# Weights of a time-warping walk: their side differences formed by the matrix engine during the walk back

**Profile.** The page is one execution under the profiler, slowest core; times in us unless marked ns, Lnnn a source line. Parts: engine busy times, 40 slices in busy tenths (PEclk is TensorE's granted clock), DMA queues, the critical chain, the costliest instruction groups (busy, mean ns, idle before and its releaser), DMA issues.

```text
span 285.3 us, 4190 instructions
## 1 busy us (share of the span) xinstructions
PE 230.8 (81%) x1284; PEld 139.5 (49%) x1284; DVE 190.0 (67%) x923; ACT 145.8 (51%) x301; POOL 34.7 (12%) x35
## 2 busy tenths in 40 slices
PE   7899977988777579300059999999999899999995
PEld 7566645444342246200039984533444685555554
DVE  7599899999999978888887966931222815211124
ACT  6776857658656473000022847885556374444330
POOL 7699940000010000000000000000000000000000
PEclk9999999799999999855559999999999999999999
DMA  5999708000000017000000000000000000430001
GB/s 150 241 224 236 183 6 288 1 1 2 0 1 1 0 37 260 1 0 0 1 0 3 2 2 0 0 0 2 0 0 0 3 1 0 147 113 2 0 0 32
DMA packets 19204, 13.86 MB, mean 49 GB/s; under 512 B 1893, under 2 KB 17006, under 8 KB 19182
## 3 DMA queue, kind: packets, MB, share of 16 engines
q1 hardware_dynamic: 19182, 13.60, 17.4%
HBM read 13.35 MB, written 0.24 MB: 48 GB/s over the span
## 4 chain that ended last, share of the span: by engine, by line
PE 52%; DVE 38%; issue 4%; SPq 2%; DMA 2%; ACT 1%; DVEq 0%; ACTq 0%
DVE region_w L1249 10%; PE ps L1060 7%; PE ps L1070 7%; DVE xsq_s L1286 7%; PE ps L949 5%; PE ps L960 5%; DVE xsq_s L1278 5%; PE ps L880 4%; DVE xsq_s L1277 4%; PE ps L754 3%; DVE region_w L1241 3%; PE ps L740 3%; DVE region_x L1244 3%; PE ps L765 2%; DVE region_x L1233 2%
## 5 line engine op out<-in xcount | busy, mean ns | idle before, releaser
L706 ACT ACTIVATE region_x<-ps,b_t 128x448 f32<-128x448 f32 x32 | 19.8, 634 | 21.5 <-PE ps L1060 19.2
L479 POOL TENSOR_TENSOR region_x<-ctx_n 100x1280 f32<-100x1280 f32 x12 | 27.9, 2322 | 4.7 <-DVE bb_n L1189 3.3
L869 PE MATMUL ps<-keys_x,ones 128*100 128x344 f32 x4 | 2.6, 802 | 29.6 <-ACT keys_x L624 29.6
L673 ACT ACTIVATE region_x<-ps,d_inv 128x512 f32<-128x512 f32 x32 | 19.4, 688 | 13.3 <-PE ps L949 13.3
L1428 DVE SCALAR_TENSOR_TENSOR region_d<-ps,b_t,region_d 128x448 f32<-128x448 f32 x7 | 4.8, 684 | 28.0 <-PE ps L1070 27.9
L1249 DVE TENSOR_TENSOR_SCAN region_w<-region_x,region_w 128x100 f32<-128x100 f32 x50 | 21.3, 426 | 2.5
L1060 PE MATMUL ps<-xt_s,region_x 128*128 128x448 f32 x56 | 22.3, 541 | 0.0
L1286 DVE CUSTOM_DVE_ANT_0 xsq_s<-xsq_s,region_x 128x101 f32<-128x101 f32 x70 | 18.6, 265 | 5.6 <-ACT region_x L590 1.7
L1070 PE MATMUL ps<-region_x,region_w 128*128 128x448 f32 x56 | 22.2, 539 | 0.0
L577 ACT ACTIVATE region_x<-region_x,tiny 128x500 bf16<-128x500 bf16 (+2 forms) x15 | 10.2, 683 | 22.2 <-DVE region_x L1233 22.2
L1196 DVE TENSOR_REDUCE aa_n<-region_x 100x10 f32<-100x1280 f32 x12 | 17.8, 1485 | 5.0 <-POOL region_x L479 5.0
(11 more groups left out here) (206 smaller groups left out, 490.0 us busy)
## 6 DMA issues: line engine op xcount, KB each, us to landing
ctx_n<-in_ctx_dram SPq DMA_DIRECT2D x24, 240.0 KB
region_x<-in_L_ffn_W_dram SPq DMA_DIRECT2D x1, 2048.0 KB, 9.1
region_d<-wt_rows SPq DMA_DIRECT2D x8, 224.0 KB, 5.5
w_s<-in_L_ffn_w_dram SPq DMA_DIRECT2D x2, 256.0 KB, 4.5
ctx_n<-in_ctx_dram SPq DMA_DIRECT2D x24, 10.0 KB
se_n<-n_L_ffn_slot_embeds_dram SPq DMA_DIRECT2D x1, 256.0 KB, 4.6
x_s<-in_x_dram SPq DMA_DIRECT2D x2, 112.0 KB
out_dram<-x_s SPq DMA_DIRECT2D x4, 56.0 KB
```

The lines of the kernel that those rows point to most:

```text
L479: g.tensor_tensor(squares[0:N, u % 2, :, :, :], rows, rows, ALU.mult).then_inc(sq_up, 1)
L673: a.activation(h_s[:, n % NHR, :], bank(H_BANKS[n % 4]), ACT.Gelu, scale=d_inv[:, k, 2 * t + h:2 * t + h + 1]).then_inc(h_up, 1)
L706: a.activation(tokens(ht_s[:, e % 2, q, :]), bank(hidden_bank(n))[:, 0:B * S].rearrange("p (b s) -> p b s", b=B), ACT.Gelu, bias=b1_t[:, n ...
```

**Timings so far.**

| what | value |
|---|---|
| median time, 3 runs | 287.62 us |
| time of the profiled execution | 287.29 us |
| span of its trace | 285.3 us |
| TensorE matmul / VectorE / ScalarE / GpSimd busy | 230.8 / 190.0 / 145.8 / 34.7 us |
| 90 to 100 us (wave): TensorE, VectorE, ScalarE busy | 6.86, 9.37, 4.61 us |
| 110 to 120 us (walk): the same | 6.43, 8.56, 0.69 us |
| 120 to 140 us (walk): the same | 0.00, 17.25, 0.00 us |
| granted TensorE clock, 90 to 100 / 120 to 140 / 150 to 160 us | 1.00 / 0.50 / 1.00 |

**Task.**

```python
def _pairwise_euclidean(a, b):
    aa = jnp.sum(a * a, axis=-1)[:, None]
    bb = jnp.sum(b * b, axis=-1)[None, :]
    ab = a @ b.T
    return jnp.sqrt(jnp.maximum(aa + bb - 2.0 * ab, 0.0))

def _dtw_cost(D):
    ...
        def col_step(left, inp):
            d_ij, up, diag = inp
            r = d_ij + jnp.minimum(jnp.minimum(up, left), diag)
            return (r, r)
    ...

def _backtrack(R, T1, T2):
    ...
        cd = jnp.where((i > 0) & (j > 0), R[jnp.maximum(i - 1, 0), jnp.maximum(j - 1, 0)], BIG)
        cu = jnp.where(i > 0, R[jnp.maximum(i - 1, 0), j], BIG)
        cl = jnp.where(j > 0, R[i, jnp.maximum(j - 1, 0)], BIG)
        choice = jnp.argmin(jnp.stack([cd, cu, cl]))
    ...

def _align_one(small, large):
    ...
    D = _pairwise_euclidean(small, large)
    R = _dtw_cost(D)
    i_idx, j_idx, valid = _backtrack(R, T_small, T_large)
    contrib = small[i_idx] * valid[:, None].astype(small.dtype)
    expanded = jnp.zeros((T_large, d), dtype=small.dtype).at[j_idx].add(contrib)
...
x = x + jnp.tanh(g_xattn[0]) * _L0_xattn_ref(ctx_1024, _layernorm(x, axis=-1))
x = x + jnp.tanh(g_ffn[0]) * _L0_ffn_ref(_layernorm(x, axis=-1), ...)
x = x + jnp.tanh(g_xattn[1]) * _L1_xattn_ref(_layernorm(x, axis=-1), ctx_1024, L1_xattn_W, L1_xattn_b)
x = x + jnp.tanh(g_ffn[1]) * _L1_ffn_ref(_layernorm(x, axis=-1), ...)
```

**Patch.**

- For wave steps 0 to 54 VectorE no longer forms the side difference. TensorE forms it from the cost table after the wave, 11 spans of five steps, latest first (`late_sides`, two float32 matmuls each); ScalarE takes its sign, TensorE adds the exit that was kept (`late_tied`), ScalarE takes that sign, and TensorE and ScalarE form the weights (`late_weighed`, `late_weights`). In the wave ScalarE only copies the exit difference of these spans to bfloat16.
- Steps 55 to 69 stay with the wave. The last two spans are (65, 69) and (69, 70) in place of (65, 68) and (68, 70); step 69's exit is taken and compared by VectorE itself, and its weights are finished by VectorE inside the first step of the walk.
- The slots' norms move from the walk's first step to its steps 4 and 5; other TensorE work of the walk comes after the late spans, and the second expert weights are loaded after the late sides.
- In the load, ScalarE squares unit 6, the last unit's transposes go to banks 0 and 1, sums of squares of units 8 to 11 come ahead of the stores, and wave step 0 comes one unit earlier.
- In the experts, the transposes of token tiles 2 and 3 move between the first hidden matmuls, one root is taken earlier, one set of warming matmuls goes, and the last expert's bias term is added before expert 6's result instead of after it.

```diff
-    SPANS = [(DG * n, DG * n + DG) for n in range(STEPS // DG - 1)] + [(STEPS - DG, STEPS - 2), (STEPS - 2, STEPS)]
+    SPANS = [(DG * n, DG * n + DG) for n in range(STEPS // DG - 1)] + [(STEPS - DG, STEPS - 1), (STEPS - 1, STEPS)]
     NSP = len(SPANS)
     SMALL_AT = 2
     SLOTS_AT = 7
+    NORMS_AT = 4
+    GM = 11
+    S_MID = DG * GM
+    NWG = NSP - 1 - GM
     EXIT = 16384.0
     TIE = 2.0 ** -60
+    AWAY = -32768.0
     RING = 6
     KEYS_A = 14
     WARM_AT = 8
...
+        exit_d = region_x[:, 0:STEPS * R // 2].bitcast(BF16).rearrange("p (s n) -> p s n", n=R)
...
-        CT_BANKS, PROD_BANKS, TURN_BANKS = (0, 1, 2), (3, 4), (5, 6)
+        CT_BANKS, PROD_BANKS = (0, 1, 2), (3, 4)
+        def turn_bank(u, k):
+            return k if u == UN - 1 else 5 + k
         SMALL_ALL = 16 * 9
         CONSTS = 6
-        SIGN_LAG, EXIT_LAG, WEIGH_LAG = 3, 4, 5
+        SIGN_LAG, EXIT_LAG, WEIGH_LAG = 3, 4, 4
         Z_BANKS, W_BANKS = (3, 4), (6, 7)
+        LAST_BANK = Z_BANKS[(NSP - 1) % 2]
+        A_BANKS, T_BANKS = (1, 2), (4, 3)
         def hidden_bank(n):
             return n if n < Q else n % 3
...
-            sp.wait_ge(gap_up, STEPS)
-            sp.wait_ge(exit_ps, NSP)
+            sp.wait_ge(gap_up, STEPS - S_MID)
+            sp.wait_ge(exit_ps, NSP - 1)
+            sp.wait_ge(side_ps, GM)
+            sp.wait_ge(last_z, 1)
             sp.dma_start(ew2_s, eW2.rearrange("e (q p) d -> p e q d", p=P)).then_inc(ew2_in, 16)
...
             for u in range(UN):
+                if u == SQ_SIDE:
+                    continue
                 t, q = unit(u)
                 pool.wait_ge(ctx_part[u], 64)
                 if u == 0:
                     pool.wait_ge(bb_up, TT)
-                if u >= 1:
-                    pool.wait_ge(sq_up, u)
+                if squared >= 1:
+                    pool.wait_ge(sq_up, squared)
                 if u >= 2:
                     pool.wait_ge(aa_pool, u - 1)
                 rows = ctx_v[0:N, 2 * q:2 * q + 2, TC * t:TC * t + TC, :]
                 g.tensor_tensor(squares[0:N, u % 2, :, :, :], rows, rows, ALU.mult).then_inc(sq_up, 1)
...
+            def squares_side(h):
+                t, q = unit(SQ_SIDE)
+                act.wait_ge(ctx_part[SQ_SIDE], 64)
+                act.wait_ge(aa_pool, SQ_SIDE - 1)
+                a.activation(squares[0:N, SQ_SIDE % 2, h, :, :], ctx_v[0:N, 2 * q + h, TC * t:TC * t + TC, :],
+                             ACT.Square).then_inc(sq_side, 1)
...
+                    squares_side(0)
+                    squares_side(1)
                 if u == EARLY_AT + 2:
                     distances(0, 7)
                 if u == UN:
                     distances(1, 7)
+            def signed_at(n):
+                m = n - SIGN_LAG
+                return (m,) if GM <= m < NSP - 2 else (m, m + 1) if m == NSP - 2 else ()
             for n in range(WEIGH_LAG + NSP):
...
-                if 0 <= n - SIGN_LAG < NSP:
-                    m = n - SIGN_LAG
-                    s0, s1 = SPANS[m]
-                    act.wait_ge(gap_up, s1)
-                    rows = side_r[:, ring(s0):ring(s0) + s1 - s0, :]
-                    a.activation(rows, rows, ACT.Sign, bias=tiny[:, 0:1]).then_inc(sign_up, 1)
-                if 0 <= n - EXIT_LAG < NSP:
+                if 0 <= n - EXIT_LAG < NSP - 1:
                     m = n - EXIT_LAG
                     s0, s1 = SPANS[m]
                     act.wait_ge(exit_ps, m + 1)
-                    a.activation(up_r[:, ring(s0):ring(s0) + s1 - s0, :], spread(Z_BANKS[m % 2], s1 - s0),
-                                 ACT.Sign).then_inc(exit_up, 1)
-                if 0 <= n - WEIGH_LAG < NSP:
+                    if m == 0:
+                        act.wait_ge(aa_pool, UN)
+                    if m < GM:
+                        a.activation(exit_d[:, s0:s1, 1:R], spread(Z_BANKS[m % 2], s1 - s0), ACT.Copy).then_inc(exit_up, 1)
+                    else:
+                        a.activation(up_r[:, ring(s0):ring(s0) + s1 - s0, :], spread(Z_BANKS[m % 2], s1 - s0),
+                                     ACT.Sign).then_inc(exit_up, 1)
+                if GM <= n - WEIGH_LAG < NSP - 1:
                     m = n - WEIGH_LAG
                     s0, s1 = SPANS[m]
-                    act.wait_ge(weigh_ps, m + 1)
-                    if m == 0:
-                        act.wait_ge(aa_pool, UN)
+                    act.wait_ge(weigh_ps, m - GM + 1)
                     a.activation(move_w[:, s0:s1, 1:R], spread(W_BANKS[m % 2], s1 - s0),
                                  ACT.Copy, bias=-EXIT).then_inc(weigh_up, 1)
+                for m in signed_at(n):
+                    s0, s1 = SPANS[m]
+                    act.wait_ge(gap_up, s1 - S_MID)
+                    rows = side_r[:, ring(s0):ring(s0) + s1 - s0, :]
+                    a.activation(rows, rows, ACT.Sign, bias=tiny[:, 0:1]).then_inc(sign_up, 1)
+                    if m == NSP - 1:
+                        act.wait_ge(sign_up, NSP - GM)
+                        a.activation(up_r[:, ring(s0), :], side_r[:, ring(s0), :], ACT.Relu, scale=-TIE).then_inc(tie_up, 1)
                 if n == SMALL_AT:
...
+            def late_side(k):
+                s0, s1 = SPANS[GM - 1 - k]
+                act.wait_ge(side_ps, k + 1)
+                if SPANS[GM - 1 - k][0] // DG % RING == (STEPS - 1) // DG % RING:
+                    act.wait_ge(last_ps, 1)
+                act.wait_ge(weigh_ps, NWG + max(0, k - RING + 1))
+                a.activation(side_r[:, ring(s0):ring(s0) + DG, :], spread(A_BANKS[k % 2], DG), ACT.Sign,
+                             bias=tiny[:, 0:1]).then_inc(side_up, 1)
+            def late_exit(k):
+                s0, s1 = SPANS[GM - 1 - k]
+                act.wait_ge(tied_ps, k + 1)
+                if SPANS[GM - 1 - k][0] // DG % RING == (STEPS - 1) // DG % RING:
+                    act.wait_ge(last_z, 2)
+                a.activation(up_r[:, ring(s0):ring(s0) + DG, :], spread(T_BANKS[k % 2], DG), ACT.Sign).then_inc(tied_up, 1)
+            def late_weights(k):
+                s0, s1 = SPANS[GM - 1 - k]
+                act.wait_ge(weigh_ps, NWG + k + 1)
+                a.activation(move_w[:, s0:s1, 1:R], spread(W_BANKS[k % 2], DG), ACT.Copy, bias=-EXIT).then_inc(weigh_up, 1)
+            for k in range(GM + 2):
+                if k < GM:
+                    late_side(k)
+                if 1 <= k <= GM:
+                    late_exit(k - 1)
+                if k >= 2:
+                    late_weights(k - 2)
             act.wait_ge(se_inv, 1)
...
             normalised(1)
+            roots(4, 2, 4)
             tiles_out(4, PAIR_BANKS[0], 0, 2)
-            roots(4, 2, 4)
             normalised(2)
...
                 for k, (c0, c1) in enumerate(TURNED):
-                    if u >= 1:
+                    if 1 <= u < UN - 1:
                         pe.wait_ge(prod_up, 2 * (u - 1) + k + 1)
                     for c in range(c0, c1):
-                        last = T.transpose(bank(TURN_BANKS[k])[0:N, (c - c0) * TP:(c - c0 + 1) * TP],
+                        last = T.transpose(bank(turn_bank(u, k))[0:N, (c - c0) * TP:(c - c0 + 1) * TP],
                                            rows_s[0:TP, u % 2, c * N:(c + 1) * N], ident[0:TP, 0:TP])
                     last.then_inc(turned_ps, 1)
...
                     pe.wait_ge(exit_up, m - 1)
                 T.matmul(spread(Z_BANKS[m % 2], s1 - s0), neg_i[:, :], least(s0, s1), start=True, stop=False)
-                T.matmul(spread(Z_BANKS[m % 2], s1 - s0), ident[:, :], cost[:, s0 + 1:s1 + 1, 0:N], start=False, stop=False)
-                pe.wait_ge(sign_up, m + 1)
+                last = T.matmul(spread(Z_BANKS[m % 2], s1 - s0), ident[:, :], cost[:, s0 + 1:s1 + 1, 0:N],
+                                start=False, stop=m < GM)
+                if m < GM:
+                    last.then_inc(exit_ps, 1)
+                    return
+                pe.wait_ge(sign_up, m - GM + 1)
                 T.matmul(spread(Z_BANKS[m % 2], s1 - s0), scaled_i[:, 1, :], side_r[:, at, :],
                          start=False, stop=True).then_inc(exit_ps, 1)
...
                 at = slice(ring(s0), ring(s0) + s1 - s0)
-                if m == 0:
+                if m == GM:
                     pe.wait_ge(small_up, 3)
-                if m >= 2:
-                    pe.wait_ge(weigh_up, m - 1)
+                if m >= GM + 2:
+                    pe.wait_ge(weigh_up, m - GM - 1)
                 T.matmul(spread(W_BANKS[m % 2], s1 - s0), scaled_i[:, 0, :], ramp[:, None, :].to_broadcast([P, s1 - s0, N]),
                          start=True, stop=False)
                 T.matmul(spread(W_BANKS[m % 2], s1 - s0), scaled_i[:, 3, :], side_r[:, at, :], start=False, stop=False)
                 pe.wait_ge(exit_up, m + 1)
                 T.matmul(spread(W_BANKS[m % 2], s1 - s0), scaled_i[:, 2, :], up_r[:, at, :],
                          start=False, stop=True).then_inc(weigh_ps, 1)
...
```

(162 more changed lines are left out.)

**Forecast.** VectorE was taken to set the time from the load's end to the walk's end. Wave 2.2, turn 1.1, norms -0.2, load 1.0, experts and end 0.7 sum to 4.8 us gained: 283.2 us predicted, range 281.6 to 285.2.

**Outcome.** Run time stayed within half a per cent, down by 0.37%.

The changed kernel takes 286.85 us (median of 20 runs) against 287.89 us before (20 runs). The ratio is 0.9963 with a 95% interval of 0.9951 to 0.9975: faster by 0.4%, about 1.0 us, where 283.2 us were forecast. The two traces compared here are of executions of 287.29 us (before) and 286.74 us (after), with spans of 285.3 and 284.6 us. Two of the 20 runs after, of 294.59 and 294.6 us, had a lower granted clock (0.936 on average) and stand outside the ratio, though not outside the median.

The account below looks back on a forecast made before the run.

Parts of the forecast that it names:

- the load: Load's end: the last transposes no longer wait 1.02 us for the stores, about 1.0 us gained.
- the wave: Wave steps: without the side subtraction each gains about 0.04 to 0.05 us, 2.0 to 2.5 us in all.
- the turn: Last scan to first reduction: 2.81 us, with 1.69 waiting for ScalarE's weights, becomes an estimated 1.6; 1.1 us gained.
- the experts: Experts: an earlier root and the moved transposes give an estimated 0.3 us.
- the end: End of the kernel: the moved bias term takes out 0.68 us, of which TensorE's last products leave about 0.4.
- I expect no wait there: Walk: the late spans keep ahead of it, some 2.3 us a span against 3.5 us for five walk steps.
- The size of a late span: TensorE during the walk: two float32 matmuls of 625 ns and five short bfloat16 ones, some 2.3 us a span.
- The way to slower: Late spans: TensorE's clock falls to 0.5, spans take over 4.5 us, the walk waits, near 289 us; slower 0.08.
- The norms' 0.2 us: Walk: the norms, hidden until now in the turn's wait for weights, cost 0.2 us.

**Why the prediction was wrong.**

The forecast was 283.2 us, 4.7 below before. The main cause of the difference is one: at the walk's end the product of the last keys came 3.4 us after its keys were ready, because TensorE was still in 20 warming multiplications (products that compute nothing and keep its clock up), which had started too late. With one exchange on ScalarE, which lets that run end in time, the kernel took 283.46 us. That this is within 0.3 us of the forecast is partly chance: of the other terms the load missed by 1.1 us and the wave, the turn and the walk by 0.5, and the experts and the end gave 0.7 more than forecast.

- **The step that failed: "I expect no wait there", said of the late spans, was all that they were taken to cost; their price in the sum was nothing.** The late spans are the side differences and weights of the first 55 steps, which TensorE and ScalarE now form during the walk. The walk's own waits were judged rightly: after the second step VectorE never waited for weights. But the forecast looked only at who reads the late weights, and not at what stands behind the late spans in the order of TensorE and ScalarE. The slots and the means, which TensorE did at 106 to 116 us before, now ran from 134.8 to 144.9. ScalarE, which takes its instructions in order, waited for the means until 144.98 and held back copies of keys that the walk had given near 141.6. On the page "PSUM — Partial Sum Buffer" of the Trainium skill, section "Engine vs sequencer instructions", the queues of ScalarE, VectorE and GpSimd are called strict FIFO; the trace agrees, the copies start at 145.57, right behind the eviction that waited 6.87 us. So the product of the early keys, and with it the warming run behind it, started 3.44 us ahead of the walk's last reduction, where it was 7.38 us before; the two take about as long as before (7.48 us against 7.63), and 3.16 us were lost from the walk's last reduction to the first product of the aligned rows. When only those copies were put ahead of the means, 3.4 us came back; when the warming run was cut from 20 to 5, 2.2 to 2.7 us; when the idle stretch of 2.59 us that TensorE has ahead of the early keys' product was filled with 10 more warming multiplications, 1.4 to 1.8 us, though the early keys' product came as late as ever: the clock then stayed at 1.00, and the warming took 4.6 us in place of 6.2 (5.25 before).
- **The size of a late span: too small.** It was put at 2.3 us, from a 625 ns mean of float32 matmul records. The trace after shows two records to one such product: 0.84 us each product, 1.67 us the pair, and with five bfloat16 products 2.73 us a span (sign evictions of the last spans start at 127.53 and 130.27). Over eleven spans that is 4.7 us more. It did not hold the walk, but it held the means, and so fed the step above: with spans of 2.3 us the means would have been there near 140.3, an estimate from these rows, and the copies would not have waited. No run tests this.
- **The way to slower was looked for in the wrong place.** The forecast feared a fall of TensorE's clock during the late spans. There it stayed at 1.00, with TensorE busy without a break from 102.7 to 133.0; it fell after the idle stretch of 2.59 us ahead of the early keys' product. The Trainium skill, page "TensorE: Matmul & The Clock Gate", section "What's actually happening", says of the gate that "the default state is throttled, and activity releases the throttle". The rows agree: 1.00 throughout where that stretch was filled, 0.50 from 149 to 152 where it was not, and 1.00 again from 153 with TensorE busy.
- **The wave: the step right, the sum a little short.** 2.0 to 2.5 us were forecast, 0.04 to 0.05 a step and not the whole subtraction of about 0.24. A step takes mostly 0.82 us after and 0.86 before. Measured from wave step 1 to the last scan: 59.67 us before, 57.93 after, 1.74 less; the last step is 0.17 us longer (1.03 from scan to scan), since its side difference now stands ahead of its minimum.
- **The turn: nearly right.** 1.1 us were forecast. The first reduction follows the last scan by 1.76 us instead of 2.81, 1.05 less, but the second waits 0.35 us for the span before it, so that 0.74 us are left. The norms' 0.2 us did not show: from the second to the last reduction it is 47.63 us before and 47.50 after.
- **The load: wrong.** 1.0 us was read off TensorE's wait of 1.02 us before the last transposes. Before, VectorE set the load's end: it had no idle time from 38.06 to 42.65, which it filled with the last stores, the last sum and wave step 0, and TensorE's wait lay beneath that. Wave step 1 starts 0.14 us later than before. By the rows the new order of sums and stores takes 0.5 us and the earlier last sum gives 0.4; with the squares of unit 6 put back on GpSimd the stretch from the last sum to wave step 1 took as long (4.41 us, against 4.40 in the changed kernel and 3.87 before). No run put the order alone back.
- **The experts and the end: the experts right, the end undersized.** From the first to the second half of the first hidden products 0.37 us were won (0.3 forecast). The last bias term taken out of the end gave 0.73 us where 0.4 were forecast: before, TensorE had its first two tiles' products done at 279.33 and waited 0.53 us for that term; after, the sums follow at 279.38. Some 0.3 us more were won between 221 and 228 us; where they come from was not tested.

**What to carry to other kernels.**

Work moved into an engine's idle stretch is paid for by whatever stands behind it in that engine's order, and in the order of the engines that evict for it: follow the chain from the moved work to the next thing that the critical path reads, and not only to the reader of the moved result. Warming multiplications cost nothing only while they end before the operand that they wait beside; when the work ahead of them moves, their start, number and place have to be set again. An idle time with a named releaser is a gain only if the waiting engine, or the one that waits for it, had nothing else to do: here 1.02 us of TensorE's waiting were worth nothing.

**What the runs showed of the hardware that was not expected.**

- A gap of 2.59 us on TensorE, behind ten microseconds of small products (busy 0.99 of the time in the trace), was followed by a fall of the granted clock from 1.00 to 0.50, though TensorE had started again some 1.2 us before the fall. The same small products with no gap behind them kept 1.00 in two kernels.
- Adding 10 useless multiplications (2.50 us) to that gap made the kernel 1.4 to 1.8 us faster, and taking 15 out behind it made it 2.2 to 2.7 us faster: where they stand decides.
- In the wave a dependent operation on VectorE starts 0.04 us after the end of its producer (44.02 + 0.43 to 44.49), and a subtraction of 0.24 us put between two dependent ones cost a step only about 0.04 us (0.86 us a step with it, 0.82 without).
